# T1 first in a free slot at borders, partial results in the recurrence's memory, cleared hooks, shared casts

## The edit

At a border T1 is formed first, straight from B12 and B11 into a slot of its own, then T2, then T3 in place; before, T3 was formed first and T1 in place after it. In w2 the partial results of a whole stage (16 blocks of 128x512 f32, 4 MB) are loaded into att during w1, added to there and stored from there, and the ring of five serves w3 alone. The hooks at the starts of stages carry no steps; the second pass has one norm step to a hook throughout and its last ones in w1 0. GpSimd's queue holds the weights of fw 1 after the first item until all residual loads of w3 0 have landed. The first four casts of x go half to VectorE and stand ahead of other work of ScalarE, and one small activation stands ahead of the first square.

```diff
--- before.py
+++ after.py
@@ -63,7 +63,7 @@
         ROLE[_s] = {"B11": 0, "T2": 1, "T4": 2, "T1": 3, "B22": 4, "B21": 5, "T3": 6}
     else:
         _w = ROLE[SEVEN[SEVEN.index(_s) - 1]]
-        ROLE[_s] = {"B11": _w["B11"], "B22": _w["T2"], "T1": _w["T1"], "T3": _w["T3"], "B21": _w["B21"],
+        ROLE[_s] = {"B11": _w["B11"], "B22": _w["T2"], "T1": _w["T3"], "T3": _w["T1"], "B21": _w["B21"],
                     "T2": _w["T4"], "T4": _w["B22"]}
 STG_AT = {"B11": 0, "B12": 1, "B21": 2, "B22": 3}
 
...
@@ -256,12 +257,12 @@
     JOBS[_h[1 + 2 * i]] += [("lb", 12 + i)]
     JOBS[_h[2 + 2 * i]] += [("lc", 12 + i), ("res", 4 + i)] + ([("la", 13 + i)] if i < 3 else [])
 for b in range(8):
-    JOBS[_h[10 + 2 * b]] += [("lite", b, 0)]
-    JOBS[_h[11 + 2 * b]] += [("lite", b, 1)]
-JOBS[_h[26]] += [("carry", 0)]
-_free = {0: _h[27:30] + hooks_of(("h2", 0))[1:-2] + hooks_of(("w3", 0))[1:]
-         + [h for i, h in enumerate(hooks_of(("fw", 1))) if i % 4 != 3],
-         1: hooks_of(("h1", 1))[1:-2] + hooks_of(("h2", 1))[1:-2]}
+    JOBS[_h[11 + 2 * b]] += [("lite", b, 0)]
+    JOBS[_h[12 + 2 * b]] += [("lite", b, 1)]
+JOBS[_h[27]] += [("carry", 0)]
+_free = {0: _h[28:30] + hooks_of(("h2", 0))[2:-2] + hooks_of(("w3", 0))[2:]
+         + [h for i, h in enumerate(hooks_of(("fw", 1))) if i % 8 != 7],
+         1: hooks_of(("h1", 1))[1:-2] + hooks_of(("h2", 1))[2:-2] + hooks_of(("w1", 0))[2:7]}
 for t in range(2):
     _seq = []
     for n in range(16 * t, 16 * t + 16, 2):
@@ -270,14 +271,12 @@
             _seq[-4] += [("stat0", 2 * t)]
             _seq[-3] = [("stat1", 2 * t)] + _seq[-3] + [("stat2", 2 * t)]
     _seq += [[], [("stat0", 2 * t + 1)], [("stat1", 2 * t + 1)], [("stat2", 2 * t + 1)]]
-    if t == 0:
-        _seq += [[]] + [[("norm", t, j)] for j in range(16)]
-    else:
-        _seq += [[("norm", t, j)] for j in range(1)] + [[("norm", t, j), ("norm", t, j + 1)] for j in range(1, 7, 2)]
-        _seq += [[("norm", t, j)] for j in range(7, 16)]
+    _seq += [[]] + [[("norm", t, j)] for j in range(16)]
     for hk, steps in zip(_free[t], _seq):
         JOBS[hk] += steps
     assert len(_seq) <= len(_free[t]), (t, len(_seq), len(_free[t]))
+JOBS[HOOK[("w1", 0), 4, 0]] += [("part", 0)]
+JOBS[HOOK[("w1", 1), 2, 0]] += [("part", 1)]
 
 
 class Tick:
...
@@ -595,7 +601,7 @@
         return n
 
     def r_total(engine, s):
-        n = max([R0[z] + 4 * N_OUT[z[0]] for z in R0 if STAGES.index(z) < STAGES.index(s)], default=0)
+        n = max([R0[z] + 4 * N_OUT[z[0]] for z in R0 if z[0] == "w3" and STAGES.index(z) < STAGES.index(s)], default=0)
         for i in range(NRING):
             done = len(range(i, n, NRING))
             if done:
@@ -752,6 +758,17 @@
                         load_raw(t, j + 2)
                 elif kind == "carry":
                     first_mid(0)
+                elif kind == "part":
+                    if i == 0:
+                        r_total(sync, s)
+                        for par in range(4):
+                            sync.wait_ge(st_n[par], 16 * 8)
+                    else:
+                        sync.wait_ge(st_y, 16 * 16)
+                    for c in range(2):
+                        sync.dma_start(out=ap(ATT, c * 8 * C, [[ATTP, 128], [C, 8], [1, C]]),
+                                       in_=ap(part_d, (2 * i + c) * 8 * 128 * C, [[C, 128], [128 * C, 8], [1, C]])
+                                       ).then_inc(ld_p, 16)
 
         def spill(s, o):
             u = U0[s] + o
@@ -767,25 +784,22 @@
                     spill(s, o - 1)
                 hook(s, o, 1)
 
-        def seven_r(s):
+        def seven_w3(s):
             n = N_OUT[s[0]]
-            src = res_d if s[0] == "w3" else part_d
-            dst = part_d if s[0] == "w3" else y_fm
             order = r_order(n)
             stg_free(sync, s)
-            if s[0] == "w3":
-                sync.wait_ge(st_res, 16 * 8)
+            sync.wait_ge(st_res, 16 * 8)
 
             def r_load(i):
                 e = R0[s] + i
                 sync.wait_ge(st_r[e % NRING], 16 * (e // NRING))
-                sync.dma_start(out=stgr(e % NRING), in_=blk_dram(src, *r_block(s, order[i]))
+                sync.dma_start(out=stgr(e % NRING), in_=blk_dram(res_d, *r_block(s, order[i]))
                                ).then_inc(ld_r[e % NRING], 16)
 
             def r_store(o, which):
                 e = R_IDX[s, (o, which)]
                 sync.wait_ge(v_r, e + 1)
-                sync.dma_start(out=blk_dram(dst, *r_block(s, (o, which))), in_=stgr(e % NRING)
+                sync.dma_start(out=blk_dram(part_d, *r_block(s, (o, which))), in_=stgr(e % NRING)
                                ).then_inc(st_r[e % NRING], 16)
                 i = e - R0[s] + 3
                 if i < len(order):
@@ -813,6 +827,11 @@
             r_store(o, "c21")
             r_store(o, "c12")
 
+        def seven_w2(s):
+            for e in r_order(N_OUT[s[0]]):
+                sync.wait_ge(v_r, R_IDX[s, e] + 1)
+                sync.dma_start(out=blk_dram(y_fm, *r_block(s, e)), in_=part(s, e)).then_inc(st_y, 16)
+
         def fw(s):
             if s[1] == 0:
                 sync.wait_ge(v_xn, 4)
...
@@ -881,6 +903,9 @@
                     if (j, h) not in seen:
                         seen.append((j, h))
                         load(("FW", s, j, h), fw_d, j + 16 * h)
+                        if t and len(seen) == 1:
+                            for i in range(NRING):
+                                gpsimd.wait_ge(ld_r[i], 16 * len(range(i, 16, NRING)))
             elif kind == "sig":
                 gpsimd.wait_ge(st_xp, 16 * 4 * (t + 1))
                 for i in range(4):
@@ -903,6 +928,8 @@
 
         def ln(k):
             tensor.wait_ge(a_sqx, k + 1)
+            if k < 2:
+                tensor.wait_ge(v_cast, k + 1)
             if k >= 2:
                 tensor.wait_ge(v_var, k - 1 if k < 4 else k)
             m, q = aux(k)
@@ -1118,15 +1145,19 @@
     def _(scalar):
         tick = Tick(a_tick)
 
+        def x_flat(k):
+            return ap(ATT, x_buf(k) * 2048, [[ATTP, 128], [1, 2048]])
+
+        def cast_x(k):
+            scalar.wait_ge(ld_x[x_buf(k)], x_count(k))
+            scalar.wait_ge(p_ln, k - 1 if k < 4 else k)
+            if k == 4:
+                scalar.wait_ge(a_trig, 8)
+            scalar.activation(out=xb_all(k), in_=x_flat(k), func=AF.Copy)
+
         def square_x(k):
             scalar.wait_ge(ld_x[x_buf(k)], x_count(k))
-            if k >= 2:
-                scalar.wait_ge(p_ln, k - 1 if k < 4 else k)
-            if k == 4:
-                scalar.wait_ge(a_trig, 8)
-            x = ap(ATT, x_buf(k) * 2048, [[ATTP, 128], [1, 2048]])
-            scalar.activation(out=xb_all(k), in_=x, func=AF.Copy)
-            scalar.activation(out=sq_all(k), in_=x, func=AF.Square).then_inc(a_sqx, 1)
+            scalar.activation(out=sq_all(k), in_=x_flat(k), func=AF.Square).then_inc(a_sqx, 1)
 
         def rstd(k):
             scalar.wait_ge(v_var, k + 1)
...
@@ -1371,10 +1403,13 @@
                     load_parts(s, "B21")
 
         scalar.wait_ge(v_const, 3)
+        tick(scalar.activation(out=vec("tmp"), in_=vec("eps"), func=AF.Square))
         square_x(0)
         square_x(1)
+        cast_x(2)
         rstd(0)
         square_x(2)
+        cast_x(3)
         rstd(1)
         square_x(3)
         rstd(2)
@@ -1661,7 +1696,7 @@
 
             at = ROLE[next_seven(s)]
             b11, b21, b22, t1, t2, t3, t4 = [ta(at[q], first, n) for q in ("B11", "B21", "B22", "T1", "T2", "T3", "T4")]
-            out, x, y = {"T3": (t3, b22, t1), "T1": (t1, t1, b11), "T2": (t2, b22, t1), "T4": (t4, b21, t2)}[what]
+            out, x, y = {"T3": (t3, b22, t3), "T1": (t1, t3, b11), "T2": (t2, b22, t1), "T4": (t4, b21, t2)}[what]
             formed[what] += 1
             vector.tensor_tensor(out=out, in0=x, in1=y, op=ALU.subtract).then_inc(v_t[what], 1)
 
@@ -1671,18 +1706,18 @@
 
             nxt = next_seven(s)
             early = EARLY[nxt] and p == 0
-            slot_left = {"T3": "m7", "T2": "m4", "T4": "m3"}
+            slot_left = {"T1": "m7", "T2": "m4", "T4": "m3"}
             if early:
                 vector.wait_ge(p_m["m3"], U0[s])
             elif what in slot_left:
                 vector.wait_ge(p_m[slot_left[what]], U0[s] + N_OUT[s[0]])
             if what == "T3":
-                landed_b(vector, nxt, "B22", p)
-                landed_b(vector, nxt, "B12", p)
+                vector.wait_ge(v_t["T1"], formed["T1"])
             elif what == "T1":
                 landed_b(vector, nxt, "B11", p)
-                vector.wait_ge(v_t["T3"], formed["T3"])
+                landed_b(vector, nxt, "B12", p)
             elif what == "T2":
+                landed_b(vector, nxt, "B22", p)
                 vector.wait_ge(v_t["T1"], formed["T1"])
             else:
                 landed_b(vector, nxt, "B21", p)
@@ -1694,12 +1729,12 @@
             n = N_OUT[s[0]]
             u = U0[s] + n - 1
```

(73 more changed lines are left out.)

## What the kernel has to compute

```python
xn = layernorm(x)
# attention branch
magnitude = sigmoid(xn @ W_mag.T + b_mag) * 5.0
mem_r, mem_i = cumsum(magnitude * xn * cos_phi), cumsum(magnitude * xn * sin_phi)
mr, mi = mem_r / sqrt(cumsum(magnitude) + 1e-8), mem_i / sqrt(cumsum(magnitude) + 1e-8)
phi_q = phi + xn @ W_q.T + b_q
context = concat([xn * cos_phi, xn * sin_phi, mr * cos(phi_q) + mi * sin(phi_q),
                  mi * cos(phi_q) - mr * sin(phi_q)])                       # 4096 wide
attn = xn + gelu((layernorm(context) * ln_g + ln_b) @ W1.T + b1) @ W2.T + b2  # 4096 -> 2048 -> 1024
# feed-forward branch
h = silu(xn @ w1.T * s1) * (xn @ w2.T * s2)                                 # 1024 -> 4096
h = gelu(h @ h1.T * h1_s)                                                   # 4096 -> 4096
h = gelu(h @ h2.T * h2_s)                                                   # 4096 -> 4096
ffn = h @ w3.T * w3_s                                                       # 4096 -> 1024
return x + attn + ffn
```

## Where the time went without the edit

| what | before |
|---|---|
| time, median of 3 runs | 3066.76 us (3063.14 to 3077.38) |
| profiled execution, its own time | 3065.99 us |
| its span, slowest core (core 4) | 3064.0 us (cores 3034.4 to 3064.0) |
| TensorE busy | 2919.2 us, 95% |
| VectorE busy | 1797.0 us, 59% |
| ScalarE busy | 914.9 us, 30% |
| mean granted TensorE clock, core 4 | 0.981 |
| stretch 33 to 755 us: TensorE busy, clock | 711.8 of 722 us, 1.00 |
| stretch 1290 to 1335 us (w3 to fw): TensorE busy, clock | 28.5 of 45 us, 0.85 |
| stretch 2510 to 2550 us (w3 to w1): TensorE busy, clock | 30.8 of 40 us, 0.87 |
| stretch 2725 to 2830 us (w2, first time): TensorE busy, clock | 78.8 of 105 us, 0.87 |
| a load xr<-res_d in the chain at 1288 us | 21.06 us |
| loads of part_d in the chain from 2746 to 2820 us | 12.02, 21.46, 13.50 us |
| sum L1666 in the chain at a border (789 us) | 2.04 us |
| cast L1128 in the head's chain, each | 1.9 us |
| waits of TensorE for L1760 at hooks near borders | 0.99, 5.32, 2.29 us |

### Its profile

How to read it: one execution, slowest core, us unless ns; L and a number is a source line. 1 busy time by engine, 2 the same in 40 slices (tenths; PEclk the granted TensorE clock), 3 DMA queues, 4 the chain that set the end, 5 groups by cost and what they waited for, 6 DMA issues and landing times.

```text
span 3064.0 us, 40214 instructions; the slowest of 8 cores (3034.4 to 3064.0 us)
## 1 busy us (share of the span) xinstructions
PE 2919.2 (95%) x13236; PEld 1327.0 (43%) x13504; DVE 1797.0 (59%) x2571; ACT 914.9 (30%) x1222; POOL 255.4 (8%) x480
## 2 busy tenths in 40 slices
PE   7999999999999998989999999999989998996999
PEld 3454444444444443434444444434434443442444
DVE  7565065766777767735526777667455545346336
ACT  3464342113234341224433434324233101110110
POOL 1000000000000000100000000000000001010000
PEclk9999999999999999999999999999989999998999
DMA  9677588877877779858867778877688887668656
GB/s 210 153 172 190 137 160 183 180 154 153 186 145 150 153 149 219 192 119 174 178 153 154 146 146 155 172 162 143 136 198 198 204 233 149 112 177 219 110 116 173
DMA packets 235338, 506.63 MB, mean 165 GB/s; under 512 B 17664, under 2 KB 115072, under 8 KB 231040
## 3 DMA queue, kind: packets, MB, share of 16 engines
q0 software_dynamic: 68544, 241.20, 49.2%
q1 hardware_dynamic: 157376, 210.41, 21.8%
q10 hardware_dynamic: 9216, 52.43, 5.3%
HBM read 616.17 MB, written 122.68 MB: 241 GB/s over the span
## 4 chain that ended last, share of the span: by engine, by line
PE 76%; DMA 9%; DVE 7%; issue 4%; ACT 2%; DVEq 0%; SPq 0%; ACTq 0%
PE ps L1028 59%; PE ps L959 10%; PE ps L985 5%; DMA ta<-spill_d 2%; DMA att<-ctx_d 2%; DVE ta L1666 2%; ACT att L1207 1%; DMA stg<-part_d 1%; DMA stg<-res_d 1%; DVE att L1602 1%; DMA xr<-part_d 1%; DMA xr<-res_d 1%; DVE att L1605 1%; DMA res_d<-att 1%; PE ps L910 0%
## 5 line engine op out<-in xcount | busy, mean ns | idle before, releaser
L1028 PE MATMUL ps<-ta,wr 128*128 128x512 bf16 x10098 | 2254.8, 383 | 93.4 <-DVE sc L1760 36.9
L1028 PEld LDWEIGHTS ps<-ta,wr 128*128 128x128 bf16 x10304 | 1012.5, 99 | 1329.7 <-issue 142.0
L959 PE MATMUL ps<-wr 128*128 128x512 bf16 x2004 | 444.3, 380 | 22.2 <-DVE stg L1769 15.4
L959 PEld LDWEIGHTS ps<-wr 128*128 128x128 bf16 x2048 | 200.2, 98 | 263.7 <-issue 27.8
L1288 ACT ACTIVATE stg<-ps,cst 128x512 bf16<-128x512 f32 x168 | 114.5, 687 | 524.6 <-DVE ps L1786 271.6
L861 POOL DMA_DIRECT2D wr<-h_t x256 | 136.0, 532 | 1489.8 <-PE ps L1028 1263.4
L1753 DVE TENSOR_TENSOR sc<-ps,sc 128x512 f32<-128x512 f32 x96 | 66.3, 691 | 279.4 <-PE ps L1028 258.0
L1645 DVE SCALAR_TENSOR_TENSOR ta<-ps,cst,sc 128x512 bf16<-128x512 f32 x128 | 92.7, 748 | 185.6 <-ACT sc L1222 114.2
L1794 DVE TENSOR_TENSOR ps<-ps,sc 128x512 f32<-128x512 f32 x96 | 66.9, 697 | 213.3 <-PE ps L1028 212.8
L1278 ACT ACTIVATE sc<-ps 128x512 f32<-128x512 f32 x96 | 56.7, 590 | 438.3 <-PE ps L1028 438.3
L985 PE MATMUL ps<-wr 128*128 128x512 bf16 x753 | 165.3, 379 | 3.1 <-DVE ta L1645 2.4
(11 more groups left out here) (145 smaller groups left out, 1732.7 us busy)
## 6 DMA issues: line engine op xcount, KB each, us to landing
wr<-h_t POOLq DMA_DIRECT2D x256, 512.0 KB, 8.6
wr<-w_t POOLq DMA_DIRECT2D x96, 512.0 KB, 7.1
spill_d<-stg SPq DMA_DIRECT2D x68, 512.0 KB, 10.0
wr<-fw_t POOLq DMA_DIRECT2D x64, 512.0 KB, 7.9
ta<-spill_d ACTq DMA_DIRECT2D x32, 896.0 KB, 13.0
ctx_d<-att SPq DMA_DIRECT2D x32, 512.0 KB, 8.9
att<-ctx_d SPq DMA_DIRECT2D x32, 512.0 KB, 8.4
ctxt_d<-att SPq DMA_DIRECT2D x32, 512.0 KB, 7.4
```

Of the source, the lines that this page charges most:

```text
L959: ins = tensor.matmul(psum[2 * q + which][:, 0:C], ring_w(item, 8 * which + k), xn_mov(s, k, half), start=(k == 0), stop=(k == 7))
L1028: ins = tensor.matmul(psum[bank][:, 0:C], ring_w(item, k), ta(slot, k), start=(start and i == 0), stop=(i == nk - 1), skip_group_check=not ...
```

## On the chip

New time over old: 0.9867, so faster.

The kernel takes 3029.28 us (median of 5 runs) where it took 3066.76 us. The ratio is 0.9867 with a 95% interval of 0.9847 to 0.9887: 1.3% faster, 37.5 us by the medians.

A forecast was written before the change was run, and what follows sets the result against it. TensorE sets the time, busy 2919.2 of 3064.0 us, so at most 145 us idle and a little clock can return. Five terms total 52 us, less 6 us for moved waits: forecast 3020 us, range 3002 to 3046.

The forecast's parts named there:

- w2's ring: Second-half residual stage w2: loading partial results ahead removes most of about 23 us of waits behind five buffers; 15 us won.
- Norm steps: Norm steps packed two to a hook stop TensorE 7.14 and 7.30 us; one to a hook wins 12 us.
- Weights held back: Border from w3 to fw, 15.4 us behind residual loads: holding weights back should halve a 21 us landing; 9 us won.
- Borders: Between large stages: T1 needs one sum less ahead, hooks at three borders leave the sum L1760's way; 12 us won.
- Head: Before fw 0, TensorE waits 20.8 us for casts and squares; one 1.9 us cast leaves ahead of first and last squares: 4 us.
- 6 us taken off for waits that only move: Deduction from the 52 us total: weights behind the held queue and the 4 MB reads compete with other transfers.
- The strongest rival that I named: Held weights at fw and norm steps in w1 starve TensorE 70 us, ending at 3085 us; slower by over 0.5%: 0.03.

## Looking back

### Why the prediction was right, and which steps of it were wrong

The forecast was 3020 us with 3002 to 3046 as its range; measured were 3029.28 us. That the total held was partly luck: two terms were wrong by more than 10 us each, others by up to 5, and the errors cancelled. Undoing one part at a time gives each part's worth, by the mean span of the cores: T1 first 16.0, w2's partial results loaded ahead 16.2, one norm step to a hook 15.2, weights held back at fw 1 13.6 us won; the first pass's cleared hooks 16.0 and the shared casts 7.2 us lost. The sum is 37.8 us of gain; measured between the two kernels were 38.9 us. (T1 is one of the sums of activations that VectorE forms at the border between two stages; fw is the stage that forms h from the normalized x, fw 0 and fw 1 its two passes; the head is what stands ahead of fw 0; a hook is a place between matmuls where steps of side work are hung.)

**The main cause.** The kernel is faster because waits of TensorE at four places were cut, each part worth 13.6 to 16.2 us: the sums at borders, w2's partial results, the norm steps of h2 1 and the residual loads ahead of fw 1. The number of matmuls is the same, 13504. About 26 of the 37 us are idle time of TensorE; the other 11 are its busy time, 2926.4 us before and 2915.8 after on the cores with complete records, because fewer matmuls run at the lower clock that follows a wait (0.50 granted in the 4 us behind one of 7 us). The terms of the forecast were sized by idle time alone. It is not faster by more because two parts of the same change made new waits in the two fw stages, each of which got 13.2 us longer.

**w2's ring, forecast 15 us.** Each partial result was to come through five buffers no more. Right. With the ring of five put back alone the kernel had waits of 5.86 and 5.97 us again and the mean span rose by 16.2 us. A load took 21.81 us behind a store of 9.18 us, and VectorE stood in order behind it.

**Norm steps, forecast 12 us.** One step of the norm to a hook in place of two. Right. With two steps in a hook put back alone TensorE had the waits of 6.19 and 7.69 us again; h2 1 grew by 20.3 us, the kernel by 15.2. The second step of a hook waited for a load (15.07 us) that left only behind the first. The 20.3 us are 14 of idle time (16.6 us against 2.3) and 6 of matmuls at a lower clock behind the two waits.

**Weights held back, forecast 9 us.** Right in mechanism, small in size. Without the hold the wait ahead of fw 1 was 16.75 us on one core, with it 2.1. I had the hold halve a landing of 21 us; the last residual load landed in 3.9 us with it and in 24.4 without, and the part was worth 13.6 us.

**Borders, forecast 12 us for T1 first and the cleared hooks together.** The step that failed is the second half of this term, "the hooks at three borders no longer stand ahead of the sum", counted as a gain. They don't stand there, and h1 0, h2 0 and w3 0 got 14.4 us shorter by this and by T1; but a step taken from one hook goes into another, and I didn't ask which. Steps of the recurrence from three more hooks went into fw 1, where a hook has 6.9 us of matmuls (32) and not 12 (56), and made TensorE wait 6.04 and 5.08 us; the norm steps there went from three hooks in four to seven in eight, with a chain between VectorE and ScalarE of 7.0 us and more in each. With the first pass's hooks put back alone fw 1 fell from 258.4 to 231.8 us, and the mean span by 16.0 us. T1 first, with the order of the last results that belongs to it, was worth 16.0 us, more than the whole term; so the two halves, forecast at 12 us, came to nothing together.

**Head, forecast 4 us.** The start came 4.3 us earlier, as forecast, but the step failed that an earlier start shortens the whole. Behind it stands a stretch in which the DMA engines are busy throughout (their share in slices of 10 us is 0.95 to 1.11 from 20 to 90 us, in both kernels), and VectorE has to wait for four 1 MB stores to land. TensorE stood for 10.86 us at 98 us where it had not stood at all. With the casts put back alone the stores landed as before, fw 0 fell from 250.0 to 239.6 us, and the mean span by 7.2 us. Why an earlier head makes the stores land later stays open.

**6 us taken off for waits that only move.** In the right direction, far too small and for another reason: the two losing parts cost 23 us, neither by held weights nor by the reads of partial results, while the four winning ones together brought 61 us where their terms, without the head's, had 48. The strongest rival that I named, held weights starving TensorE at fw, did not occur (the wait ahead of fw 1 was 2.1 us, and no wait in fw was for weights), and norm steps in w1 0 cost nothing that the trace shows (its idle time fell from 10.0 to 5.3 us).

### What to carry to other kernels

When a change clears work from one place of a static schedule, write down where each step lands and compare it with the slack there: here the same steps had 12 us to hide in at one place and 6.9 at the other, and the move cost 16 us net. An earlier start can be worth less than nothing where the stretch behind it is full of transfers, as here (DMA share 0.95 to 1.11); look at that share first. Where a wait names an innocent instruction, look at what stands ahead of it on its engine: two waits here, put down to a sum of a product and one of weights, came from loads through a small ring, and one of them was paid in the next stage. And count behind each wait what it costs in clock: 11 of the 37 us were that.

### What the runs showed of the hardware that I had not expected

- Issuing a DMA can itself take long. SyncE's issue of a residual store took 0.36 us in the kernel before (at most 0.376) and up to 10.05 us in the kernel after, with the DMA engines busy throughout in both kernels; the next store left only then. What makes an issue long is not shown.
- The last residual load of 256 KB landed in 3.9 us with the weights' queue held back and in 24.4 us without, while the median of 13 such loads hardly moved (7.0 and 8.6 us). The median would have hidden what TensorE waits for.
- After a wait of 10.86 us the granted clock of TensorE was 0.50 in the next 4 us and 0.83 in the 4 us after that, so the wait cost more than its length.
